# Sixteen run-time addressed loads per tile: split over two issuing engines, or all on SyncE

## What was changed

SyncE issues all sixteen loads of every tile; ScalarE's part and its semaphores go. The first rows are read from `starts` into registers four at a time, ahead of the four loads that use them, and their bounds are asserted instead of checked at run time.

```diff
-SP_WINDOWS = 10
+BATCH = 4
...
-        def sp_windows(t):
-            return TROWS if t == 1 else SP_WINDOWS
...
-            def window(t, c):
-                row = sp.value_load(starts[0:1, t * TROWS + c:t * TROWS + c + 1], min_val=0, max_val=EDGES)
-                sp.dma_start(win[t % 2][:, c, :], edge_rows[bass.ds(row, P), :]).then_inc(win_sp[t % 2], 16)
+            def first_row(t, c):
+                return nc.s_assert_within(sp.value_load(starts[0:1, t * TROWS + c:t * TROWS + c + 1]), 0, EDGES,
+                                          skip_runtime_bounds_check_because="a block starts after as many of the EDGES sorted rows as lie before it")
...
-                for c in range(sp_windows(t)):
-                    window(t, c)
+                for first in range(0, TROWS, BATCH):
+                    firsts = [first_row(t, c) for c in range(first, first + BATCH)]
+                    for k, row in enumerate(firsts):
+                        sp.dma_start(win[t % 2][:, first + k, :], edge_rows[bass.ds(row, P), :]).then_inc(win_sp[t % 2], 16)
...
-            def windows(t):
-                if sp_windows(t) == TROWS:
-                    return
-                if t >= 2:
-                    act.wait_ge(agg_psum, QUARTERS * (t - 1))
-                stored = act.value_load(need[0:1, t:t + 1], min_val=16, max_val=16 * STEPS)
-                act.wait_ge(rows_out, stored)
-                act.sem_inc(act_stands, 1)
-                for c in range(sp_windows(t), TROWS):
-                    row = act.value_load(starts[0:1, t * TROWS + c:t * TROWS + c + 1], min_val=0, max_val=EDGES)
-                    act.dma_start(win[t % 2][:, c, :], edge_rows[bass.ds(row, P), :]).then_inc(win_act[t % 2], 16)
...
-            act.wait_ge(need_ready, 1)
-            windows(0)
-            windows(1)
...
-                if t + 2 < STEPS:
-                    windows(t + 2)
...
-                dve.wait_ge(win_sp[at], 16 * sum(sp_windows(k) for k in range(at, t + 1, 2)))
-                if sp_windows(t) < TROWS:
-                    dve.wait_ge(win_act[at], 16 * sum(TROWS - sp_windows(k) for k in range(at, t + 1, 2)))
+                dve.wait_ge(win_sp[at], 16 * TROWS * (t // 2 + 1))
```

More of the change, by code:

```diff
@@ L276, in gnn_kernel @@
         y, ysq, x1 = (carve((2 * RT + k) * at, TROWS) for k in range(3))
-        assert RT == 2 and SP_WINDOWS < TROWS
+        assert RT == 2 and TROWS % BATCH == 0
         xsum = sb("xsum", [P, TROWS])
@@ L388, in gnn_kernel @@
         win_sp = [sem(f"win_sp{n}") for n in range(2)]
-        win_act = [sem(f"win_act{n}") for n in range(2)]
         x1_back = [sem(f"x1_back{n}") for n in range(2)]
```

## What the kernel has to compute

```
aggr = segment_sum(x[col], row, num_segments=100000)   # row = src (uniform), col = dst, 50000 edges
z    = layernorm(x + relu(aggr @ W.T + b))
```

## Where the time went without the edit

| | |
|---|---|
| median of 3 runs | 2112.0 us (2110.76 to 2113.8) |
| profiled execution, its own time | 2110.83 us |
| its span | 2108.5 us |
| busy, share of the span | PE 59%, DVE 65%, ACT 31%, POOL 57% |
| PE busy from 1800 to 1900 us | 93.23 us of 100 |
| SyncE's first window load of three tiles in a row | at 1760.11, 1776.65 and 1792.90 us |

### Profiler output for the unedited kernel

One profiled execution on the slowest core, in us unless ns is written; L12 is line 12 of the kernel. 1 busy time (PEld: TensorE's weight loads), 2 busy tenths in 40 slices (PEclk: granted clock), 3 DMA queues, 4 the chain that ended last, 5 costly groups with the idle time before them and its releaser, 6 DMA issues.

```text
span 2108.5 us, 23714 instructions
## 1 busy us (share of the span) xinstructions
PE 1254.5 (59%) x4601; PEld 956.7 (45%) x4601; DVE 1369.6 (65%) x2248; ACT 657.4 (31%) x1478; POOL 1206.6 (57%) x1299
## 2 busy tenths in 40 slices
PE   0113544545444454544445105999999999999996
PEld 0001322323222232323233104878888888888885
DVE  8577576767767666776767552676656566566665
ACT  0001144434444444444444301222222222222222
POOL 0004777777777777777777557777777775000000
DMA  6573444444343434434343424555555555333332
GB/s 113 168 310 118 146 147 129 118 117 136 104 132 106 129 109 126 126 112 134 104 132 102 153 49 108 146 144 142 145 152 144 144 142 135 103 96 94 97 106 61
DMA packets 218853, 267.62 MB, mean 127 GB/s; under 512 B 145801, under 2 KB 151398, under 8 KB 218491
## 3 DMA queue, kind: packets, MB, share of 16 engines
q1 hardware_dynamic: 120207, 152.42, 24.6%
q0 software_dynamic: 42336, 51.61, 11.3%
q10 hardware_dynamic: 56148, 61.95, 8.8%
HBM read 157.71 MB, written 110.79 MB: 127 GB/s over the span
## 4 chain that ended last, share of the span: by engine, by line
POOL 26%; issue 19%; DVE 17%; PE 15%; DMA 9%; ACTq 7%; ACT 3%; another core or an unknown queue 3%; DVEq 1%; SPq 0%; POOLq 0%
POOL ring L632 20%; DMA ring<-edge_pairs,pair_idx 6%; POOL delta_table L636 5%; PE wide L1031 5%; PE p_feat L1021 5%; ACTq L856 4%; PE p_rows L995 3%; DVE feats L1265 3%; ACTq L857 3%; PE wide L988 2%; DVE xsum L1283 1%; DMA edge_rows<-ring 1%; DVE pair_tile L1292 1%; DVE K L1120 1%
## 5 line engine op out<-in xcount | busy, mean ns | idle before, releaser
L632 POOL DMA_INDIRECT ring<-edge_pairs,pair_idx x392 | 379.1, 967 | 177.8 <-issue 110.0
L636 POOL DMA_INDIRECT delta_table<-ring,row_idx x392 | 392.5, 1001 | 133.4 <-issue 111.2
L632 POOL DMA_INDIRECT ring<-x_table,dst_idx x392 | 373.7, 953 | 147.5 <-issue 115.2
L1031 PE MATMUL wide<-w_t,pair_tile 64*128 64x64 f32 x1568 | 385.1, 424 | 52.0 <-ACT pair_tile L863 52.0
L1021 PE MATMUL p_feat<-pair_tile 128*64 128x128 f32 x1568 | 385.2, 427 | 36.2 <-DVE pair_tile L1471 35.8
L1031 PEld LDWEIGHTS wide<-w_t,pair_tile 64*128 64x128 f32 x1568 | 348.6, 325 | 119.7 <-ACT pair_tile L863 70.4
L988 PE MATMUL wide<-feats,w 96*128 96x512 f32 x196 | 203.3, 1141 | 276.2 <-DVE feats L1270 276.2
L1021 PEld LDWEIGHTS p_feat<-pair_tile 128*64 128x64 f32 x1568 | 307.1, 223 | 60.7 <-DVE pair_tile L1471 38.7
L863 ACT ACTIVATE pair_tile<-p_feat 64x512 f32<-64x512 f32 x196 | 115.2, 588 | 644.6 <-PE p_feat L1021 625.1
L763 ACT ACTIVATE wide<-pair_tile,xneg 128x64 f32<-128x64 f32 x720 | 178.4, 299 | 258.6 <-DVE xneg L1285 252.6
L981 PE MATMUL p_feat<-ident,ring 128*32 128x128 f32 x392 | 101.0, 414 | 237.9 <-DVE ring L1246 237.8
(11 more groups left out here) (240 smaller groups left out, 1361.3 us busy)
## 6 DMA issues: line engine op xcount, KB each, us to landing
delta_table<-c_tile SPq DMA_DIRECT2D x49, 512.0 KB, 2.7
pair_tile<-delta_table SPq DMA_DIRECT2D x49, 512.0 KB, 5.4
x_table<-pair_tile ACTq DMA_DIRECT2D x49, 512.0 KB, 5.6
pair_tile<-x_table SPq DMA_DIRECT2D x49, 512.0 KB
pair_tile<-in_x SPq DMA_DIRECT2D x48, 512.0 KB, 4.1
pair_tile<-edge_rows SPq DMA_DIRECT2D x496, 32.5 KB
edge_rows<-ring POOLq DMA_DIRECT2D x49, 260.0 KB
out<-c_tile ACTq DMA_DIRECT2D x24, 512.0 KB
```

The source lines that it names most:

```text
L632: pool.indirect_dma_start(out=target, out_offset=None, in_=table, in_offset=bass.IndirectOffsetOnAxis(ap=at, axis=0)).then_inc(ready, 16)
L636: pool.indirect_dma_start(out=table, in_=source, in_offset=None, out_offset=bass.IndirectOffsetOnAxis(ap=at, axis=0), bounds_check=top, oo ...
L1031: ins = pe.matmul(gp[:, c, :], aggr[:, c * P:(c + 1) * P], w_t[:], start=True, stop=True)
```

## A guess before measuring

The prediction took TensorE, busy 93% of the time in the second layer, as the limit: 2112 - 52 (waits for ScalarE's copy) - 4 (start) = 2056, plus 2 for late loads, gives 2058 us, range 2047 to 2080.

## On the chip

Change in run time: +0.3%.

The kernel after takes 2117.4 us (median of 20 runs, 2111.7 to 2124.9) against 2111.2 us before (20 runs). The ratio is 1.003, 95% interval 1.002 to 1.004: slower by 6 us, where 54 us less were forecast. The profiled execution took 2119.48 us, its span is 2117.3 us.

What follows compares the result with a forecast made beforehand.

Steps and rivals of the forecast that it cites:

- TensorE's waits for ScalarE's copy, 52 us, go: Second layer: ScalarE issues six loads before its copy; without them TensorE's 1.30 us wait goes, 52.0 us over all tiles.
- Sixteen unchecked loads cost SyncE 0.6 to 0.7 us each, 10 to 11 us a tile, with 1 us of slack for the rows: Second layer, SyncE: rows there after about 14 us; first add starts 17 us after release, one-hots need 1.5.
- The likely way to lose was that reading and issue, not the check, carry the cost: SyncE's loads: sixteen at checked pace make a tile 19 to 20 us, kernel about 2260 us; slower given 0.05.
- neither bound: SyncE's cost of a load: 0.6 to 0.7 us estimated unchecked, or the checked pace, 1.07 us.
- At the start, tile 1's loads take 7 us less, of which 4 reach the end: Start of the stage: tile 1's loads, already all on SyncE, shorten 7 us; some 4 count, TensorE being still at tile 0.
- 2 us for loads that land late: Second layer: 2 us added to the sum for loads that now and then land late on a single queue.
- Reads four together help: SyncE's stream: with first rows read four together, a load was estimated at 0.6 to 0.7 us; no separate gain given.

## Afterwards

### Why the prediction was wrong

The forecast was 2058 us; the kernel took 2117 us.

- *TensorE's waits for ScalarE's copy, 52 us, go.* Right. With all loads on SyncE they are 0.0 us, and the copy follows its add by 0.03 us.

- *Sixteen unchecked loads cost SyncE 0.6 to 0.7 us each, 10 to 11 us a tile, with 1 us of slack for the rows.* This is the step that failed, a term that was sized too small. A load costs 0.82 us: 0.297 us for the read of its first row and 0.52 us for register arithmetic and issue. The estimate started from two unchecked loads 0.48 us apart, near the 0.52, and so left 0.12 to 0.22 us for a read, without a row for it; the trace of the kernel before has reads of 0.27 us, 0.29 us from a read's start to what follows it. Reading four ahead saves nothing, since reads follow each other at 0.297 us. Ahead of the loads SyncE spends 0.8 us on the count of stored rows, and 1.3 us go to reads and issues that take longer than usual. Its stream is 15.3 us a tile up to the last load, where 11 to 12 had been allowed, and the rows land 2.4 us later. With 0.7 us until SyncE starts and 2.0 us for VectorE's first one-hots, TensorE's first add comes 20.4 us after the buffer came free, where it could have come after 17: 3.4 us late in a round of two tiles, so a tile takes 16.88 us and not 15.2.

- *What that does.* **The main cause of the outcome is that SyncE's stream of reads and issues is longer than the two window buffers leave time for, so TensorE's wait moved from ScalarE's copy to the sorted rows**: 52.0 us of waits went, and the wait for VectorE's one-hots, which need the rows, rose from 35.8 to 95.9 us. It is shown by taking fifteen of a tile's sixteen reads away with the bytes, the queue and the number of loads unchanged: 2043.3 us, SyncE through in 8.5 us, and that wait at 23.7 us. It isn't the single queue. Nor was the split itself the cost of the kernel before: with the run-time check taken out alone and ScalarE still issuing six loads, the kernel took 2051.0 us, since ScalarE's block of issues shrank from a median of 5.55 to 4.51 us, about the 1.1 us that TensorE had waited for it in a tile. The move alone, with the checks, took 2264 us. So the check was worth 60 us where it stood (49 us of the waits for the copy, 6 us at the start of the stage), and the move gave all of that back.

- *The likely way to lose was that reading and issue, not the check, carry the cost.* Right in kind. The move with checks was forecast at 2260 us and took 2264 us. What lay between, a load at 0.82 us that fits neither bound, was not priced. The time is steep there: with reads one at a time, the check's 0.27 us a load is the difference between 2089.1 and 2264.0 us.

- *At the start, tile 1's loads take 7 us less, of which 4 reach the end.* They took 4.4 us less (13.6 against 18.0), and TensorE's wait for that tile fell by 5 us. But by the first add of tile 3 the gain was gone, 52.2 us after that of tile 0 in both kernels.

- *2 us for loads that land late.* Also sized too small. With reads one at a time, moving ScalarE's store away from the last loads took the kernel from 2089.1 to 2076.4 us. So the store there costs 13 us where 2 had been allowed. With neither the batch nor the store in the way 18 us above the forecast are left, by elimination those of the loads' own cost.

- *Reads four together help.* Wrong: with the reads one at a time the same kernel took 2089.1 us, 1% less than before the change. 28 us of the 59 us missed are the batch's. It doesn't lengthen SyncE's stream in the mean (15.27 against 15.25 us); the rows land later (2.41 against 1.72 us). In 10 of 45 tiles of the kernel after, ScalarE's 512 KB store of a finished tile was issued up to 1.7 us ahead of the last load, and the rows were used 3.55 us after that load's issue instead of 2.2 us; with reads one at a time that was so in one tile. With all loads on SyncE, read singly and checked, it was 3.3 us in 8 such tiles and 2.0 us in the others, so it doesn't take a batch. With the store moved behind the next tile's first copy the batched kernel took 2085.2 us and the unbatched one 2076.4 us, so 19 of the batch's 28 us hang on the store's place; how much of that is late landings and how much slower reads isn't shown. The Trainium skill, "DMA: Bandwidth & Descriptors", section "Issuing engines are not separate DMA queues", says that DMAs of all issuing engines run on the same 16 DMA engines and interleave. The late landings agree: a store that ScalarE issued goes with 1.3 us more for a load that SyncE issued. With only the first four reads single the kernel took 2094.6 us. How the four reads bring the store and the last load together stays open.

- The same section of the Trainium skill says that issuing from several engines saves only the time to initiate, usually small beside the DMA. Here it is not small: sixteen loads of 32.5 KB take 13.1 us to initiate, and the rows are in use some 1.8 us after the last issue, and two issuing engines (2051.0 us) beat one (2089.1 us with the same reads).

### What to carry to other kernels

Count a run-time addressed load by its parts in the issuing engine's own stream: here read, check, arithmetic and issue added up and didn't overlap, and their sum over a buffer's round, with landing and first use, has to fit. When loads block an engine that has other work, first make each cheaper where it stands; a small shortening of the block may be the whole gain (here a block shorter by 1.0 us a tile went with 60 us less in all), while moving all of them can make a new longest stream. If a transfer decides when the next stage starts, see what large transfers are issued just ahead of it, on any engine.

### What was unexpected of the hardware

- Register reads from SBUF take 0.27 us each however many follow each other, but up to 1.66 us at times. Two traces of the same stretch, reads of SyncE in the kernel after and in the same kernel with ScalarE's 512 KB store moved behind the next tile's first copy (ns min/median/max):
```profile
L560 SPq TENSOR_LOAD <-starts x732: 260/269/1657, 1320.0 to 2075.0; - x183
```
```profile
L560 SPq TENSOR_LOAD <-starts x728: 260/268/1037, 1320.4 to 2041.6; - x182
```
  Their excess over 0.268 us is 0.89 us a tile in the first and 0.61 us in the second (tiles 3 to 30), so part of it goes with the store. In the first, 57 of the 73 reads that took over 0.4 us ended within 3.5 us of the issue of a 512 KB store or load of `x1`.
- The run-time check costs 0.27 us a load on SyncE (1.09 against 0.81 to 0.82 from load to load) and 0.21 us on ScalarE (1.03 against 0.82). On both it is a register operation of 0.147 us, an assertion of 0.018 us, and the gaps around them.
- A DMA that ScalarE issues need not wait for the activation ahead of it in the program. With the 512 KB store put behind a square of 1.04 us, without a semaphore between them, the store was issued at 1966.02 us and the square started at 1966.50.
- The granted clock of this stage was 1.00 in the profiled executions of the kernels before and after, and 0.50 (1.2 GHz) in those with fifteen of sixteen reads left out, with the check alone out, and with store moved and reads one at a time. Yet the matmuls of `add_rows` took the same 427 to 428 ns, a group of eight still followed the last by 1.90 us, and TensorE wasn't the slower for it. The four runs with fifteen reads left out had granted clocks of 0.55, 0.82, 0.55 and 1.00 over the whole and took 2042.2 to 2044.2 us:
```profile
1320.00:1780.00 460.00, 460.00 (x1943) 405.75 (x1942) 312.05 (x375) 137.74 (x213) 353.47 (x416) 0.50 0.59 153
```
  (Fifteen reads left out: stretch, length, busy us and count of PE, PEld, DVE, ACT and POOL, granted clock, DMA share, GB/s.) What lowers it here wasn't looked into.
